# Attention 0 with prob scores in 32-row strips of the array, and maxima of two heads from paired banks

## The edit

The prob side has no masked queries any more: each matmul takes only its head's 32 rows, of keys and of queries, and the two heads of a pair are issued one behind the other, after a single wait for both banks; on the diagonal the two causal-mask matmuls follow them. The max side keeps its 128-row matmuls on masked queries but handles two heads in a step, with an even pair of banks and one reduction over both. The order of banks is laid out anew in each quad, and the body of the loop is cut 7 blocks later.

```diff
-        with ExitStack() as s:
-            qT_b2 = sb("qT_b2", [P, 2, GW], F32R, s)
...
-            qn_b = sb("qn_b", [P, GW], F32R, s)
-            qT_b1 = sb("qT_b1", [P, 2, GW], F32R, s)
+            qn_b = sb("qn_b", [P, 2, GW], F32R, s)
...
-        qT_b = [[xT_lo[:, hd * GW:(hd + 1) * GW] for hd in range(4)], [qT_b1[:, 0, :], qT_b1[:, 1, :], qT_b2[:, 0, :], qT_b2[:, 1, :]]]
...
@@ -1028,6 +1024,7 @@
 
         BLOCKS = TILES * (TILES + 1) // 2
         LAG = 76
+        ALIGN, CUT = LAG - 0.5, LAG + 7
 
         def a0_steps():
 
...
@@ -1043,28 +1040,26 @@
                 for g in range(GROUPS):
                     start, end = m_at(before[g]), m_at(before[g + 1])
                     tb = end + 4
-                    build = max(tb - 2 * BLOCKS, base - 56 + 4 * g) if g < 3 else base + 12
+                    build = max(tb - 2 * BLOCKS, base - 52 + 4 * g) if g < 3 else base + 12
                     add(build, "RAW", g)
                     add(build + 1, "BUILD", g)
                     add(start - 10, "TQ", g)
                     add(start - 7 if g else base, "TK", g)
-                    done = before[g]
                     add(start - 6, "MASK", "TQ", g, 0)
                     add(start - 5, "MASK", "TQ", g, 1)
+                    done = before[g]
                     for t in range(GT):
                         width = g * GT + t + 1
-                        for hd in range(4):
-                            for c in range(g + 1):
-                                k0, k1 = width * c // (g + 1) * P, width * (c + 1) // (g + 1) * P
-                                add(m_at(done), "MX", g, t, hd, c, k0, k1, item)
+                        for c in range(g + 1):
+                            k0, k1 = width * c // (g + 1) * P, width * (c + 1) // (g + 1) * P
+                            for pair in range(2):
+                                add(m_at(done), "MX", g, t, pair, c, k0, k1, item)
                                 item += 1
-                                done += (k1 - k0) / P / 4
+                                done += (k1 - k0) / P / 2
                     add(end - 0.01, "MC", g)
                     add(end + 1, "NM", g)
                     tb = (tb - 1, base + LAG - 3.5, base + LAG + 10, tb)[g]
                     add(tb, "TB", g)
-                    add(tb + 1.5, "MASK", "TB", g, 0)
-                    add(tb + 2.5, "MASK", "TB", g, 1)
 
                     for kt in range(4 * g + 4):
                         at = s_at(before[g] + 4 * min(kt, 4 * g) + sum((4, 3, 2, 1)[:max(kt - 4 * g, 0)]))
...
@@ -1089,13 +1084,26 @@
                     add(before_at(before[3] + 16 * (g + 1)) + 2 if g < 3 else m_at(before[3]) + 1, "KS", g)
             steps = sorted(steps, key=lambda s: s[0])
 
-            placed, users = [], []
+            placed, last, cursor, quad = [], [None] * 4, 0, 0
+            of = lambda step: "T" if step[2] in ("TQ", "TK") else step[2]
             for step in steps:
-                if step[2] in ("TQ", "TK", "MX", "TB", "TO", "YT", "WC", "P1", "P2", "P3", "P4"):
-                    placed.append((step, len(users) % 4, users[-4] if len(users) > 3 else None))
-                    users.append(step)
+                if step[0] > quad * BLOCKS + ALIGN:
+                    cursor, quad = 0, quad + 1
+                if step[2] == "MX":
+                    cursor += cursor % 2
+                    bank = cursor % 4
+                    pair = [last[bank], last[bank + 1]]
+                    same = None not in pair and of(pair[0]) == of(pair[1])
+                    placed.append((step, bank, [max(pair, key=steps.index)] if same else pair))
+                    last[bank] = last[bank + 1] = step
+                    cursor += 2
+                elif step[2] in ("TQ", "TK", "TB", "TO", "YT", "WC", "P1", "P2", "P3", "P4"):
+                    bank = cursor % 4
+                    placed.append((step, bank, [last[bank]]))
+                    last[bank] = step
+                    cursor += 1
                 else:
-                    placed.append((step, None, None))
+                    placed.append((step, None, []))
             return placed
 
         a0_order = a0_steps()
...
@@ -1106,23 +1114,24 @@
         def a0_walk(eng, act_on, first, last, quad_of=lambda quad: quad):
             for (at, quad, kind, *args), bank, before_it in a0_order:
                 if first <= at < last:
-                    act_on(eng, quad_of(quad), kind, args, bank, before_it and (quad_of(before_it[1]), *before_it[2:]))
+                    act_on(eng, quad_of(quad), kind, args, bank, [(quad_of(b[1]), *b[2:]) for b in before_it if b])
 
         def a0_window(eng, act_on, start):
 
-            a0_walk(eng, act_on, start, LAG)
+            a0_walk(eng, act_on, start, CUT)
             with eng.Fori(0, QUADS - 1) as q:
-                a0_walk(eng, act_on, BLOCKS + LAG, 2 * BLOCKS + LAG, lambda quad: q + (quad - 1))
-            a0_walk(eng, act_on, 3 * BLOCKS + LAG, 5 * BLOCKS)
+                a0_walk(eng, act_on, BLOCKS + CUT, 2 * BLOCKS + CUT, lambda quad: q + (quad - 1))
+            a0_walk(eng, act_on, 3 * BLOCKS + CUT, 5 * BLOCKS)
 
         MX_CREDIT = 1000
-        MXS, SS = 160, 160
+        MXS, SS = 80, 160
 
         def a0_wait_bank(pe, before_it):
 
-            if before_it is None:
-                return
-            quad, kind, g, *rest = before_it
+            for quad, kind, g, *rest in before_it:
+                a0_wait_user(pe, quad, kind, g, rest)
+
+        def a0_wait_user(pe, quad, kind, g, rest):
             if kind == "MX":
                 pe.wait_ge(mx_done, MXS * quad + rest[-1] + 1 + MX_CREDIT)
             elif kind in ("TQ", "TK"):
...
@@ -1168,15 +1177,17 @@
                     last = nc.tensor.transpose(ps[:, bank, t * P:(t + 1) * P], src[:, g * GT + t, :, :].rearrange("p h k -> p (h k)").bitcast(F32), identf[:])
                 last.then_inc(tqk_ps, 1)
             elif kind == "MX":
-                g, t, hd, c, k0, k1, item = args
-                if t == hd == c == 0:
+                g, t, pair, c, k0, k1, item = args
+                if t == pair == c == 0:
                     pe.wait_ge(qm_done, 8 * quad + 2 * g + 2)
                     pe.wait_ge(tqk_done, 8 * quad + 2 * g + 2)
-                o = ps[:, bank, 0:k1 - k0]
+                w = k1 - k0
                 diag = k1 == (g * GT + t + 1) * P
-                last = nc.tensor.matmul(o, qT_m[:, g % 2, hd, t * P:(t + 1) * P], kT_m[:, k0:k1], start=True, stop=not diag)
+                for i in range(2):
+                    last = nc.tensor.matmul(ps[:, bank + i, 0:w], qT_m[:, g % 2, 2 * pair + i, t * P:(t + 1) * P], kT_m[:, k0:k1], start=True, stop=not diag)
                 if diag:
-                    last = nc.tensor.matmul(o[:, k1 - k0 - P:], cmaskT[:], identb[:], start=False, stop=True)
+                    for i in range(2):
+                        last = nc.tensor.matmul(ps[:, bank + i, w - P:w], cmaskT[:], identb[:], start=False, stop=True)
                 last.then_inc(mx_ps, 1)
             elif kind == "TB":
                 g, = args
...
@@ -1188,18 +1199,20 @@
                 g, kt, half = args
                 jd, u = a0_jd(g, kt), a0_unit(g, kt)
                 if kt == 0 and half == 0:
-                    pe.wait_ge(bm_done, 8 * quad + 2 * g + 2)
+                    pe.wait_ge(tb_done, 4 * quad + g + 1)
                 if kt == 4 * g and half == 0:
                     pe.wait_ge(kts_done, 4 * quad + g + 1)
-                for hd in (2 * half, 2 * half + 1):
-                    i = 4 * u + hd
-                    keys, queries = kT_s[:, kt * P:(kt + 1) * P], qT_b[g % 2][hd]
-                    pe.wait_ge(exp0_done, SS * quad + (i - 2 if i > 2 else 0) + CREDIT)
-                    diag = kt >= 4 * g
-                    last = nc.tensor.matmul(ps[:, 4 + i % 3, jd * P:], keys, queries[:, jd * P:], start=True, stop=not diag)
-                    if diag:
-                        last = nc.tensor.matmul(ps[:, 4 + i % 3, jd * P:(jd + 1) * P], identb[:], cmaskT[:], start=False, stop=True)
-                    last.then_inc(s0_ps, 1)
+                i0 = 4 * u + 2 * half
+                wait_apart(pe, exp0_done, SS * quad + (i0 - 1 if i0 > 1 else 0) + CREDIT, pe_turn)
+                diag = kt >= 4 * g
+                for i, hd in ((i0, 2 * half), (i0 + 1, 2 * half + 1)):
+                    rows = slice(32 * hd, 32 * hd + HR)
+                    o = nc.tensor.matmul(ps[:, 4 + i % 3, jd * P:], kT_s[rows, kt * P:(kt + 1) * P], qn_b[rows, g % 2, jd * P:], start=True, stop=not diag)
+                    if not diag:
+                        o.then_inc(s0_ps, 1)
+                if diag:
+                    for i in (i0, i0 + 1):
+                        nc.tensor.matmul(ps[:, 4 + i % 3, jd * P:(jd + 1) * P], identb[:], cmaskT[:], start=False, stop=True).then_inc(s0_ps, 1)
                 if half and kt:
                     a0_pe_values(pe, quad, g, kt - 1)
```

(23 more changed lines are left out.)

## The computation

```python
q = jnp.concatenate([q_c, _apply_rope(q_e, cos, sin)], axis=-1)
k = jnp.concatenate([k_c, _apply_rope(k_e, cos, sin)], axis=-1)
scores = jnp.einsum('bhqd,bhkd->bhqk', q, k) * scale
scores = jnp.where(causal[None, None], scores, -jnp.inf)
att = jax.nn.softmax(scores, axis=-1)
y = jnp.einsum('bhqk,bhkd->bhqd', att, v)
return y.transpose(0, 2, 1, 3).reshape(b, t, c) @ Wc
```

## Where the time went without the edit

| what | us |
|---|---|
| three runs | 1618.02, 1619.9, 1623.43 |
| profiled execution, time | 1618.77 |
| its span | 1617.0 |
| its mean granted TensorE clock | 0.959 of full |
| TensorE matmul busy | 1465.1 (91%) |
| VectorE busy | 1140.1 (71%) |
| ScalarE busy | 965.1 (60%) |
| share of the chain that ended last, L1199 (prob scores) | 9% |
| share of that chain, L1177 (max scores) | 9% |
| share of that chain, L1157 (values) | 9% |

### One profiled run, no edit

How to read it: one execution, slowest core, us unless ns; L and a number is a source line. 1 busy time by engine, 2 the same in 40 slices (tenths; PEclk the granted TensorE clock), 3 DMA queues, 4 the chain that set the end, 5 groups by cost and what they waited for, 6 DMA issues and landing times.

```text
span 1617.0 us, 25550 instructions
## 1 busy us (share of the span) xinstructions
PE 1465.1 (91%) x7612; PEld 1032.7 (64%) x7612; DVE 1140.1 (71%) x2429; ACT 965.1 (60%) x1647; POOL 374.1 (23%) x470
## 2 busy tenths in 40 slices
PE   4999996999999999999989999878988799878887
PEld 3787774555555555555557787666766588766666
DVE  6567776976766767677327778778787677867765
ACT  3678862166666666666768888644543355444454
POOL 7000003223132130310000002844443000034444
PEclk9999997999999999999989999989998799999999
DMA  6111100000000000000003111122221100022222
GB/s 190 37 40 53 40 27 1 1 1 2 1 3 1 1 3 1 1 1 1 1 28 125 47 52 40 66 79 78 104 80 59 39 13 19 28 79 80 104 79 79
DMA packets 23949, 68.08 MB, mean 42 GB/s; under 512 B 2592, under 2 KB 13088, under 8 KB 19552
## 3 DMA queue, kind: packets, MB, share of 16 engines
q1 hardware_dynamic: 23120, 66.67, 11.9%
q10 hardware_dynamic: 720, 0.04, 0.0%
HBM read 65.26 MB, written 1.44 MB: 41 GB/s over the span
## 4 chain that ended last, share of the span: by engine, by line
PE 68%; DVE 18%; ACT 6%; issue 6%; POOL 1%; DVEq 0%; DMA 0%; ACTq 0%; POOLq 0%
PE ps L457 12%; PE ps L458 11%; PE ps L459 11%; PE ps L1199 9%; PE ps L1177 9%; PE ps L1157 9%; DVE hs L936 3%; DVE mx L1307 2%; ACT hs_hi L880 2%; DVE xn L433 1%; PE ps L1574 1%; DVE hs_lo L912 1%; PE ps L1201 1%; PE ps L1179 1%; DVE nt L419 1%
## 5 line engine op out<-in xcount | busy, mean ns | idle before, releaser
L1307 DVE TENSOR_REDUCE mx<-ps 128x1 f32<-128x512 f32 (+3 forms) x640 | 352.5, 605 | 136.2 <-PE ps L1177 84.5
L1287 ACT ACTIVATE prob<-ps 128x512 f32<-128x512 f32 (+3 forms) x640 | 304.1, 535 | 152.4 <-PE ps L1199 75.4
L1177 PE MATMUL ps<-kT_m,qT_m 128*128 128x512 f32 (+3 forms) x640 | 231.2, 429 | 4.5 <-POOL qT_m L1365 1.9
L724 ACT ACTIVATE h<-ps,b1T 128x512 f32<-128x512 f32 x256 | 165.7, 682 | 74.6 <-PE ps L459 65.0
L735 DVE TENSOR_TENSOR h_lo<-h,h_hi 128x1024 fp32r<-128x1024 f32 x128 | 158.8, 1242 | 46.1 <-ACT h_hi L729 45.9
L1177 PEld LDWEIGHTS ps<-kT_m,qT_m 128*128 128x128 f32 x640 | 117.7, 197 | 111.6 <-DVE mx L1307 89.0
L912 DVE TENSOR_TENSOR hs_lo<-hs,hs_hi 128x512 fp32r<-128x512 f32 x136 | 121.3, 892 | 86.5 <-ACT hs_hi L880 85.5
L834 POOL TENSOR_TENSOR sgw<-sg,cwb1a 128x512 f32<-128x512 f32 x64 | 87.6, 1372 | 302.0 <-ACT sg L898 300.1
L1157 PE MATMUL ps<-prob,vq 128*32 128x512 f32 (+3 forms) x1280 | 149.9, 541 | 0.0
L880 ACT ACTIVATE hs_hi<-hs 128x512 fp32r<-128x512 f32 x136 | 85.7, 630 | 102.9 <-DVE hs L936 95.3
L729 ACT ACTIVATE h_hi<-h 128x1024 fp32r<-128x1024 f32 x128 | 135.8, 1061 | 6.3
(11 more groups left out here) (231 smaller groups left out, 2933.2 us busy)
## 6 DMA issues: line engine op xcount, KB each, us to landing
cwb<-cwd SPq DMA_DIRECT2D x32, 512.0 KB, 3.5
cwb1a<-cwd SPq DMA_DIRECT2D x16, 1024.0 KB, 4.7
cwb1b<-cwd SPq DMA_DIRECT2D x16, 1024.0 KB, 4.7
wraw<-in_W SPq DMA_DIRECT2D x16, 256.0 KB, 3.3
m1raw<-in_m SPq DMA_DIRECT2D x1, 3264.0 KB, 11.8
tabq<-in_rope SPq DMA_DIRECT2D x8, 256.0 KB, 3.1
tabk<-in_rope SPq DMA_DIRECT2D x4, 512.0 KB, 4.3
a0raw<-in_a0down SPq DMA_DIRECT2D x1, 1536.0 KB, 11.1
```

The costliest lines, as they stand in the source:

```text
L724: nc.scalar.activation(h[:, c, :], ps[:, c, :], ACT.Gelu, bias=b1T[:, e * CH + c:e * CH + c + 1]).then_inc(h_done, 1)
L1177: last = nc.tensor.matmul(o, qT_m[:, g % 2, hd, t * P:(t + 1) * P], kT_m[:, k0:k1], start=True, stop=not diag)
L1287: nc.scalar.activation(prob[:, (u % 2) * 4 + hd, jd * P:], ps[:, 4 + i % 3, jd * P:], ACT.Exp, scale=SCALE0).then_inc(exp0_done, 1)
L1307: nc.vector.tensor_reduce(out=mx0[:, g % 2, t, hd, c:c + 1], in_=ps[:, bank, 0:k1 - k0], axis=AX.X, op=ALU.max).then_inc(mx_done, 1)
```

## Measured

Run time went up by 6.4%.

The changed kernel took 1725.99 us (median of 4 runs, 1720.18 to 1732.46) against 1621.66 us for the kernel before in the same comparison: ratio 1.0639, 95% interval 1.0585 to 1.0692. It is 104 us slower where 37 us less were forecast.

What follows compares the result with a forecast made beforehand. TensorE's in-order queue was taken to bound attention 0. The terms -65 + 32 - 4 - 2 + 2 gave about -37 us, so 1583 us, range 1550 to 1614.

Steps and rivals of the forecast that it cites:

- TensorE's queue bounds the stage: Attention 0, about 560 us: TensorE's in-order queue is the bound, so only what shortens that queue counts.
- +2 us for the new coupled waits: Attention 0: waits that newly tie buffers together were to add 2 us to the kernel's time.
- strips overlap, for 65 us (0.2 us a pair): Prob matmul pairs in different 32-row strips overlap, cutting their 145 us on the chain by nearly half, about 65 us.
- The changes of tile shape, an estimated 0.1 us for 320 pairs, 32 us: Prob pairs in attention 0: more changes between narrow and full tiles take back 32 us of the saving.
- VectorE's cheaper reductions, -4 us: Max side: pairing removes 320 reduction starts of about 150 ns, paying only at the stage's start, 3 to 4 us.
- GpSimd's masks, -2 us: Prob side: GpSimd's masks go away, a few us at the head turns, entered as -2 us.
- the 5 us that the tail was to give: Tail of attention 0, 54 of 60 us matrix-bound with ScalarE at 41: a gain of about 5 us.
- The strongest way to the other side, 1628 us: Attention 0: no overlap or 64 us of exposed weight loads, plus TensorE waiting for whole reductions; 1628 us; slower given 0.10.

## Afterwards

### Why the prediction was wrong

The main cause of the 104 us is that the change ties buffers together in pairs, in a stage where TensorE's queue had no idle time: the two steps that do so cost 35 + 20 us, and 25 + 15 of them stand in the traces as TensorE's idle time for an exponential or a reduction. The strips do overlap, but the changes of the array's shape use up about what that saves, and with strips the granted clock is lower: 29 us. The rest, 20 us, came with the new order of steps. By the ratios of kernels that differ in one step each, times 1620 us (each step good to 3 to 10 us by the intervals):

| kernel | ratio to before | us over before | step |
|---|---|---|---|
| new order and even banks, each bank by itself | 1.0125 | 20 | 20 |
| + both banks in one wait and one reduction | 1.0248 | 40 | 20 |
| + prob matmuls in pairs, two of three banks in one wait | 1.0461 | 75 | 35 |
| + 32-row strips (the whole change) | 1.0639 | 104 | 29 |

- **That TensorE's queue bounds the stage** was right: 100.00 of 100 us busy before. That is why every wait put into it counts.
- **"+2 us for the new coupled waits"** is the step that failed most: 55 us in its place. Prob matmuls in pairs that wait for two of the three prob banks cost 35 us in this kernel, and 27 us when put alone into the kernel before. The first matmul of a pair now stands for an exponential of 0.60 us that it did not need: TensorE's idle time put down to that went from 2.4 us to 27.6, and in the kernel before from 1.4 to 16.8. The rest of the 35 is not explained; the pair step also has a wait instruction apart from the matmul and another place for the causal masks, which were not tried by themselves. Maxima over two banks in one wait and one reduction cost 20 us more, with TensorE's idle time for a reduction up from 2.8 us to 18.1.
- **That strips overlap, for 65 us (0.2 us a pair)** was right as a mechanism and the size was wrong. A pair of strips took 0.43 us at 512 columns and 0.26 at 128, which is about one column per cycle for two heads and some 0.2 us fixed. So it replaced full-width pairs of 0.47 us (a max pair behind), 0.55 (a mask pair ahead) and 0.56 or more (value tiles behind), and saved 0.04 to 0.13 us, never half.
- **The changes of tile shape, an estimated 0.1 us for 320 pairs, 32 us,** came close as far as the step ahead goes: with strips behind it, it took 0.21 us for 0.10, or 0.54 for 0.45. Its source was misread, as the 0.67 us for a max pair was set against the 0.48 of a prob pair; from start to start a max pair behind value tiles took 0.57 us (500.82 to 501.39 in the kernel before). What the term left out is the fixed 0.2 us of the pair itself. So at the full clock the strips come out near even, and not 33 us ahead. The Trainium skill, in "TensorEngine Tiling (Array Packing)", Key Properties, says that "Changing tiling mode (not just tile) drains the TensorE"; by that rule each pair between full matmuls pays at both ends, and the trace agrees, with 0.11 us ahead of it and the fixed 0.2 us of the pair.
- **The granted clock** was not in the sum. With strips the kernel spent about 252 us at 1.2 GHz, without them, all else equal, 170, and without them it took 29 us less; the value matmuls, the same in both, took 166 us against 151. Near the end of attention 0, where the prob scores and values run without the max side, the clock was 0.54 with TensorE recorded busy for 28 of 30 us; with full-width matmuls it was 1.00 at 27 of 30. On the order of the kernel before, the clock was 0.929 to 0.947 with strips and 0.956 to 0.963 without. So the strips lower the clock; how they do it is open, and so is how much of the 29 us is the clock beyond those 15 us of the value matmuls.
- **VectorE's cheaper reductions, -4 us:** the instruction did fall, from 2 x 685 ns to 1224, but the start of the stage became slower. With both banks tied, VectorE was busy 39 of 50 us there and the granted clock 0.63; with each bank by itself 48 of 50 us and 0.84.
- **The new order and the even banks** were in no term and cost 20 us, together with the later cut of the loop. Which of the three it is was not tried. GpSimd's masks, -2 us, were not measured by themselves, and the 5 us that the tail was to give stood in the text but not in the sum.
- The strongest way to the other side, 1628 us, named two things: changes of shape at 0.2 us a pair, and waits for a whole 1.1 us reduction. The second came true, at 0.96 to 1.24 us, and the first about so, as 0.1 us ahead of the pair and 0.2 us in it. No sum was given for it, and the size was far too small: it lacked the prob side's pair wait, the order and the clock.

### What to carry to other kernels

Set what overlapping narrow tiles save against the changes of shape around them: here one pair of 512 columns won 0.04 to 0.13 us and the change in front of it cost about 0.1. More strips between two changes should pay better; that was not tried. Where one engine's queue is the bound, an instruction that takes two buffers at once out of three or four can cost more in waits than it saves; count the free buffers at each wait first. Try the tied waits on the old instructions first: here that alone showed a loss of 27 us.

### What the runs showed of the hardware

Two 32-row matmuls in different strips overlap in their columns (0.17 us for 384 columns of both) and leave some 0.2 us a pair that does not depend on the columns. The granted clock can stay low while TensorE is recorded busy without a gap: in the kernel with strips and a wait for each head it was 0.63 over 40 us with 40.00 us busy, after a turn between quads. With the same order of steps and nearly the same busy share, the kernel of strips stayed at 1.2 GHz longer than that of full-width matmuls (0.86 against 0.97, 0.88 against 0.95, 0.54 against 1.00 in like stretches). On the order of the kernel before it was the same way: 0.929 to 0.947 over the span in four runs with strips, 0.956 to 0.963 without, both in pairs after one wait. Why strips do so was not tried.
